# Linear attention and adaptive convolution on 8 cores: keys projected to token-major, with an fp32 sum over tokens

**Profiler page.** One profiled execution on the slowest core, in us unless ns is written; L12 is line 12 of the kernel. 1 busy time (PEld: TensorE's weight loads), 2 busy tenths in 40 slices (PEclk: granted clock), 3 DMA queues, 4 the chain that ended last, 5 costly groups with the idle time before them and its releaser, 6 DMA issues.

```text
span 416.0 us, 6114 instructions; the slowest of 8 cores (411.3 to 416.0 us)
## 1 busy us (share of the span) xinstructions
PE 353.8 (85%) x2046; PEld 303.4 (73%) x2046; DVE 317.8 (76%) x530; ACT 275.1 (66%) x491; POOL 266.8 (64%) x184
## 2 busy tenths in 40 slices
PE   0000089999999999999999997999999999999996
PEld 0000077799889989998998896777777788888885
DVE  3687676988888888888888885498884577777775
ACT  0300526999999999999999985479996344444441
POOL 2400002988898889888988984499996355444451
PEclk9999999999999999999999999699999999999999
DMA  7999967245345344433444354677571144544445
GB/s 206 317 345 345 345 196 190 76 153 133 122 127 154 102 137 143 152 110 118 154 151 115 117 151 134 197 226 279 165 228 63 58 197 202 202 193 182 186 199 203
DMA packets 24928, 73.57 MB, mean 177 GB/s; under 512 B 2624, under 2 KB 3008, under 8 KB 24640
## 3 DMA queue, kind: packets, MB, share of 16 engines
q1 hardware_dynamic: 24896, 73.17, 53.0%
HBM read 47.99 MB, written 26.21 MB: 178 GB/s over the span
## 4 chain that ended last, share of the span: by engine, by line
PE 79%; SPq 9%; DMA 6%; DVE 2%; ACT 2%; issue 1%; DVEq 0%; POOL 0%; ACTq 0%
PE PS L929 21%; PE PS L707 21%; PE PS L850 11%; SPq L257 9%; PE PS L725 6%; DMA x_sb<-x 4%; PE PS L757 3%; PE PS L766 3%; PE PS L758 3%; PE PS L745 3%; PE PS L759 3%; DMA xt<-q_dram 1%; PE PS L907 1%; PE PS L682 1%; DVE x_sb L1143 0%
## 5 line engine op out<-in xcount | busy, mean ns | idle before, releaser
L707 PE MATMUL PS<-xhl,wqk 128*128 128x512 f32 x384 | 104.7, 408 | 0.3 <-ACT wqk L506 0.3
L929 PE MATMUL PS<-xhl,e_hl 128*128 128x512 f32 (+1 forms) x378 | 84.7, 386 | 0.0
L929 PEld LDWEIGHTS PS<-xhl,e_hl 128*128 128x128 f32 x378 | 70.2, 188 | 14.3
L389 POOL TENSOR_TENSOR xt_hl<-xt,xt_hl 128x1024 fp32r<-128x1024 f32 x31 | 68.5, 2210 | 14.7 <-ACT xt_hl L534 14.7
L707 PEld LDWEIGHTS PS<-xhl,wqk 128*128 128x128 f32 x384 | 67.5, 189 | 12.0 <-issue 0.5
L460 POOL TENSOR_TENSOR xhl<-x_sb,xhl 128x512 fp32r<-128x512 f32 x32 | 41.9, 1309 | 48.6 <-ACT xhl L660 45.2
L396 POOL TENSOR_TENSOR work<-work,bn 128x512 f32<-128x512 f32 x32 | 58.5, 1827 | 21.3 <-DVE bn L1043 21.3
L660 ACT ACTIVATE xhl<-x_sb 128x512 fp32r<-128x512 f32 x62 | 39.0, 633 | 45.1 <-PE PS L929 45.1
L1184 DVE SCALAR_TENSOR_TENSOR x_sb<-PS,sm,x_sb 128x512 f32<-128x512 f32 (+1 forms) x65 | 46.0, 742 | 20.7 <-PE PS L929 20.6
L966 DVE BATCH_NORM_STATS2 bn<-x_sb 128x6 f32<-128x512 f32 x56 | 34.9, 682 | 15.2 <-DMA x_sb<-x 15.1
L685 PE MATMUL PS<-sm,group 128*128 128x2 f32 x2 | 0.6, 350 | 53.4 <-DVE sm L975 53.4
(11 more groups left out here) (217 smaller groups left out, 725.3 us busy)
## 6 DMA issues: line engine op xcount, KB each, us to landing
xt<-x_tok SPq DMA_DIRECT2D x32, 512.0 KB, 4.1
x<-x_sb SPq DMA_DIRECT2D x31, 512.0 KB, 2.7
x_sb<-x SPq DMA_DIRECT2D x12, 1024.0 KB, 21.8
q_dram<-work SPq DMA_DIRECT2D x32, 256.0 KB, 2.3
work<-q_dram SPq DMA_DIRECT2D x9, 512.0 KB, 4.9
x_sb<-x SPq DMA_DIRECT2D x7, 512.0 KB, 19.7
xt<-q_dram SPq DMA_DIRECT2D x7, 512.0 KB, 4.8
work<-se_w SPq DMA_DIRECT2D x4, 512.0 KB, 5.1
```

The lines of the kernel that those rows point to most:

```text
L389: gp.tensor_tensor(xt_hl[:, :, S1C:S1C + C], xt_v[:, g % 2, :, :], xt_hl[:, :, 0:C].bitcast(F32), ALU.subtract).then_inc(xtl_ready, 1)
L707: last = mm(dst, wqk[:, a, h, w * HID:(w + 1) * HID], xhl[:, g % 2, b, h, :], start=(n == 0), stop=(n == len(PARTS) * NH - 1))
L929: last = mm(final(n, o, cols), WS[:, a, h, o * P:(o + 1) * P], parts[:, b, h, cols], start=(h == 0 and m == 0), stop=(h == NH - 1 and m == ...
```

**Timings so far.**

- time, median of 2 runs: 416.84 us (415.98 to 417.69)
- the profiled execution's own time: 417.69 us
- its span on the slowest core (core 2): 416.0 us (cores: 411.3 to 416.0)
- TensorE matmul busy: 353.8 us, 85%
- TensorE weight load busy: 303.4 us, 73%
- VectorE (DVE) busy: 317.8 us, 76%
- ScalarE (ACT) busy: 275.1 us, 66%
- GpSimd (POOL) busy: 266.8 us, 64%
- chain that ended last: PE 79%, SP's queue 9%, DMA 6%
- key and query stage: about 62 to 263 us

**Task.**

```python
x = x + L0(_gn(x), qkv_w, conv_w, conv_b, gamma, beta)      # _gn: group norm, 32 groups
x = x + L1(_gn(x), w_conv, w_se1, w_se_out)

def L0(x, ...):                                             # HEADS 4, DIM_HEAD 32
    qkv = jnp.einsum('oc,bchw->bohw', qkv_w, x).reshape(B, 3, HEADS, DIM_HEAD, N)
    q, k, v = (qkv[:, 0], qkv[:, 1], qkv[:, 2])
    q = jax.nn.softmax(q, axis=-2) * scale                  # over the 32 of a head
    k = jax.nn.softmax(k, axis=-1)                          # over the 16384 tokens
    v = v / N
    context = jnp.einsum('bhdn,bhen->bhde', k, v)
    out = jnp.einsum('bhde,bhen->bhdn', context, q)
    y = jnp.einsum('oc,bchw->bohw', conv_w, out) + conv_b[None, :, None, None]
    y = (y - mean) * jax.lax.rsqrt(var + EPS)               # per channel over (h, w)
    return y * gamma + beta

def L1(x, ...):
    pooled = jnp.mean(x, axis=(2, 3))
    hid = jax.nn.silu(pooled @ w_se1.T)
    adapt = (hid @ w_se_out.T).reshape(B, O, C)
    return jnp.einsum('bihw,boi->bohw', x, w_conv + adapt)
```

**Patch.**

- Keys and queries of a chunk come from one token-major projection: 128 positions of x are the stationary side, the 256 columns of wqk the moving one, four tiles of six matmuls. transpose_k, transpose_q, copy_qc, copy_eT and low_e go.
- The maximum over tokens is taken per tile row by DVE (k_max), transposed, reduced, and the running maximum is transposed back to a row (k_row) that is subtracted from the keys on DVE before the exp. For chunk 0 these two transposes stand inside the projection of chunk 1.
- The sum over tokens (product_S) is four fp32 matmuls on the unsplit tokens; high_tokens and low_tokens go.
- x is centred with the group mean (NM) when it is split; so the split of chunks 0 and 1 comes after the statistics. One half of the low part is DVE's, the other POOL's.
- gram_q has the outer product of the sums of q taken off (ps_mu), so the variance of y comes from it alone; the mean is applied later, and A is taken from PSUM.
- The first query loads wait for other events and use six buffers; in the final convolution WS is made for half 1 first.

```diff
 
             for u in range(2):
                 sp.wait_ge(q_st[u], 16 * (NCH // 2 - 2))
-            sp.wait_ge(xtl_ready, NCH - 1)
+            sp.wait_ge(qk_ps, NCH - 1)
             load_queries(0)
-            sp.wait_ge(qt_ps, NCH)
+            sp.wait_ge(xl_ready, NCH - 1)
+            load_queries(2)
+            sp.wait_ge(S_ps, NCH - 1)
             load_queries(1)
+            spill(NCH - 3)
+            spill(NCH - 2)
             sp.wait_ge(S_ps, NCH)
-            load_queries(2)
...
+            def low(g):
+                pool.wait_ge(xm_ready, g)
+                pool.wait_ge(xh_ready, NH * g)
+                gp.tensor_tensor(xhl[:, g % 2, 1, 1, :], x_mid[:, g % 2, :], xhl[:, g % 2, 0, 1, :].bitcast(F32),
+                                 ALU.subtract).then_inc(xl_ready, 1)
+
...
+            def high(g, h):
+                if g >= 2:
+                    act.wait_ge(qk_ps, g - 1)
+                sc.activation(xhl[:, g % 2, 0, h, :], x_sb[:, g, h, :], ACT.Identity, bias=NM[:, h:h + 1]).then_inc(xh_ready, 1)
+
+            act.wait_ge(nm_ready, 1)
+            high(0, 0)
...
+            def centred(g):
+                if g >= 3:
+                    act.wait_ge(xl_ready, g - 2)
+                sc.activation(x_mid[:, g % 2, :], x_sb[:, g, 1, :], ACT.Identity, bias=NM[:, 1:2]).then_inc(xm_ready, 1)
 
             def exp_k(g):
                 u = g % 2
-                act.wait_ge(negmax_ready, g + 1)
-                if g >= 2:
-                    act.wait_ge(eT_ps, g - 1)
-                sc.activation(e_k[:, u, :], ps_k[u], ACT.Exp, bias=shifts[:, (g + 1) % 3, 0:1],
-                              accum_out=k_sum[:, :] if g == NCH - 1 else None).then_inc(ek_ready, 1)
+                act.wait_ge(k_shift, g + 1)
+                sc.activation(e_tok[:, u, :, :], e_tok[:, u, :, :], ACT.Exp).then_inc(ek_ready, 1)
...
+            def copy_row(g):
+                act.wait_ge(krow_ps, g + 1)
+                sc.activation(k_row, ps_krow, ACT.Copy).then_inc(krow_ready, 1)
+
+            centred(1)
+            high(1, 1)
+            high(1, 0)
             for g in range(NCH - 1):
+                if g + 2 < NCH:
+                    centred(g + 2)
+                    high(g + 2, 1)
                 if g >= 1:
...
+                    high_q(g - 1)
+                if g + 2 < NCH:
+                    high(g + 2, 0)
+                copy_row(g)
...
+                exp_q(g)
+                exp_k(g)
+                rescale(g)
+                if g >= 2:
+                    copy_qT(g - 2)
+
...
+            act.wait_ge(acc_done, NCH)
+            sc.activation(z_diag, ident[:, :], ACT.Copy, scale=acc[:, C:C + 1]).then_inc(zdiag_ready, 1)
             act.wait_ge(sT_ps, 1)
             sc.activation(sT[:, 0, :], ps_sT[0], ACT.Copy, scale=RR[:, 0:1]).then_inc(sT_act, 1)
-            copy_qT(NCH - 2)
+            copy_qT(NCH - 1)
 
...
+            def project(g, tiles=range(NT)):
+                if g >= 1:
+                    pe.wait_ge(xl_ready, g)
+                    pe.wait_ge(xl_dve, NH + g)
                 if g >= 2:
...
-                    pe.wait_ge(q_shift, g)
-                tokens_of(ps_qt, qc[:, g % 2, :]).then_inc(qt_ps, 1)
+                    pe.wait_ge(q_shift, g - 1)
+                    pe.wait_ge(k_shift, g - 1)
+                for t in tiles:
+                    n = 0
+                    for h in range(NH):
+                        if g == 0:
+                            pe.wait_ge(wh_ready, h + 1)
+                            pe.wait_ge(xl_dve, h + 1)
+                        for a, b in PARTS:
+                            if g == 0 and a == 1:
+                                pe.wait_ge(wl_ready, h + 1)
+                            last = mm(ps_qk[g % 2][:, t, :], xhl[:, g % 2, b, h, t * P:(t + 1) * P], wqk[:, a, h, :],
+                                      start=(n == 0), stop=(n == len(PARTS) * NH - 1))
+                            n += 1
+                if t == NT - 1:
...
+                    last.then_inc(qk_ps, 1)
+
+            def transpose_max(g):
+                pe.wait_ge(kmax_ready, g + 1)
+                transpose(ps_kmax, k_max, ident[:, :]).then_inc(kmax_ps, 1)
+
+            def row_of_max(g):
+                pe.wait_ge(negmax_ready, g + 1)
+                transpose(ps_krow, shifts[:, (g + 1) % 3, 0:1].to_broadcast([P, P]), ident[:, :]).then_inc(krow_ps, 1)
...
+            def product_S(g, tiles=range(NT)):
+                pe.wait_ge(ek_ready, g + 1)
+                pe.wait_ge(xt_in[g % 2], 16 * (g // 2 + 1))
+                if 1 <= g < NCH - 1:
                     pe.wait_ge(acc_done, g)
...
+                for t in tiles:
+                    last = mm(ps_S[g], e_tok[:, g % 2, t, :], xt_v[:, g % 2, t, :], start=(t == 0), stop=(t == NT - 1))
+                if t == NT - 1:
+                    last.then_inc(S_ps, 1)
 
...
+            project(0)
+            project(1, range(1))
+            transpose_max(0)
+            project(1, range(1, NT - 1))
+            row_of_max(0)
+            project(1, range(NT - 1, NT))
+            product_S(0)
+            pe.wait_ge(spread_ready, 1)
+            for h in range(NH):
+                ins = mm(ps_vbias, spread[:, h, :], wT[:, h, 2 * HID:3 * HID], start=(h == 0), stop=(h == NH - 1))
+            ins.then_inc(vbias_ps, 1)
+            transpose_max(1)
+            row_of_max(1)
+            for g in range(2, NCH - 1):
+                project(g)
+                if g == 2:
+                    transpose_max(2)
+                    product_S(1, range(NT - 1))
+                    row_of_max(2)
+                    product_S(1, range(NT - 1, NT))
+                    pe.wait_ge(vbias_ready, 1)
+                    gram_matrix(0)
+                    transpose_back(0)
+                    continue
+                gram_matrix(g - 2)
+                transpose_back(g - 2)
+                transpose_max(g)
+                product_S(g - 1, range(NT - 1))
+                row_of_max(g)
+                product_S(g - 1, range(NT - 1, NT))
...
+            project(NCH - 1)
...
+            transpose_max(NCH - 1)
+            product_S(NCH - 2, range(NT // 2))
+            row_of_max(NCH - 1)
+            product_S(NCH - 2, range(NT // 2, NT))
+            gram_matrix(NCH - 2)
             transpose_back(NCH - 2)
+            product_S(NCH - 1)
...
+            pe.wait_ge(mu_ready, 1)
+            transpose(ps_mu, mu[:, 0:1].to_broadcast([P, P]), ident[:, :]).then_inc(mu_ps, 1)
 
 
...
@@ -845,6 +797,8 @@
                 for h in range(NH):
...
+            def low_half(g, h):
+                v_.scalar_tensor_tensor(xhl[:, g % 2, 1, h, :], x_sb[:, g, h, :], NM[:, h:h + 1],
+                                        xhl[:, g % 2, 0, h, :].bitcast(F32), ALU.add, ALU.subtract).then_inc(xl_dve, 1)
+
             def low(g):
-                dve.wait_ge(xh_ready, g + 1)
-                v_.tensor_tensor(xhl[:, g % 2, 1, :, :], x_sb[:, g, :, :], xhl[:, g % 2, 0, :, :].bitcast(F32),
-                                 ALU.subtract).then_inc(xl_ready, 1)
+                dve.wait_ge(xh_ready, NH * g + 1)
...
+            v_.tensor_scalar(xhl[:, 0, 0, 1, :], x_sb[:, 0, 1, :], NM[:, 1:2], None, ALU.add)
+            dve.drain()
+            dve.wait_ge(xh_ready, 1)
+            for h in range(NH):
+                low_half(0, h)
...
             def maximum_k(g):
-                u = g % 2
-                dve.wait_ge(k_ps, g + 1)
-                v_.tensor_reduce(shifts[:, g % 3, 1:2], ps_k[u], axis=AXX, op=ALU.max, negate=True)
+                dve.wait_ge(qk_ps, g + 1)
+                v_.tensor_reduce(k_max, ps_k[g % 2].rearrange("p t c -> p c t"), axis=AXX, op=ALU.max).then_inc(kmax_ready, 1)
+
+            def heads_of(q):
+                return q.rearrange("p t (e d) -> p t e d", d=DH)
+
+            qm4 = qm[:, :].rearrange("p (t e) -> p t e", e=HEADS)
+
+            def maximum_q(g):
+                v_.tensor_reduce(qm4, heads_of(ps_q[g % 2]), axis=AXX, op=ALU.max)
+
+            def running_max(g):
+                dve.wait_ge(kmax_ps, g + 1)
+                v_.tensor_reduce(shifts[:, g % 3, 1:2], ps_kmax, axis=AXX, op=ALU.max, negate=True)
                 dve.drain()
                 if g >= 2:
                     dve.wait_ge(alpha_ready, g - 1)
                 v_.tensor_reduce(shifts[:, (g + 1) % 3, 0:1], shifts[:, g % 3, :], axis=AXX, op=ALU.min)\
                   .then_inc(negmax_ready, 1)
 
+            def shift_k(g):
+                dve.wait_ge(krow_ready, g + 1)
+                if g >= 2:
+                    dve.wait_ge(S_ps, g - 1)
+                v_.tensor_tensor(e_tok[:, g % 2, :, :], ps_k[g % 2], k_row[:, None, :].to_broadcast([P, NT, P]),
+                                 ALU.add).then_inc(k_shift, 1)
...
+            low(1)
             for g in range(NCH - 1):
...
                 maximum_k(g)
...
+                maximum_q(g)
+                running_max(g)
+                shift_q(g)
```

(69 more changed lines are left out.)

341 lines of the change are left out of this document (87 added, 254 removed).

**Forecast.** The prediction took TensorE to bound the changed stage, with DVE and ACT close behind. From 416.8 us it took 4.4 (loop), 1 (head) and 3.5 (tail) to reach 408 us, range 401 to 415 us.

**After the run.** The edit saved 0.6% of the run time.

The changed kernel took 415.5 us (median; 414.9 to 417.1), the kernel before, on the same chip, 417.9 us: ratio 0.994, 95% interval 0.992 to 0.997. That is about 2.4 us gained where 9 were forecast, just outside the range of 401 to 415 us. The profiled execution took 416.0 us.

A forecast was written before the change was run, and what follows sets the result against it.

The forecast's parts named there:

- The loop: Key and query loop: a chunk takes 5.85 us instead of 6.00, over 29 chunks 4.4 us gained.
- The allowance of 0.21 us for waiting on the maximum: Loop: added per chunk because the maxima's transpose has only 0.87 us of other TensorE work ahead of it.
- gram matrix: Loop, TensorE's part of one chunk: 0.47 us.
- transposes: Loop, TensorE's part of one chunk: eight transposes of about 0.79 us removed, four more take 0.40 us.
- the two small transposes: Loop, TensorE's part of one chunk: they add 0.20 us.
- the projection: Loop, TensorE: becomes 24 matmuls of 256 columns at 0.119 us, 2.87 us a chunk.
- the fp32 products: Loop, TensorE: four fp32 token products replace twelve, 1.70 us a chunk, 0.27 us more.
- DVE and ACT at 5.4 us a chunk: Loop: both lose work too, to about 5.4 us each, so they follow closely behind TensorE.
- The rival, a chain of handoffs for the maximum: Loop: waits between engines bring the period to 6.4 us, the time to 424 us; slower given 0.08.
- The head: Before the steady loop: centring waits for the mean, but fewer products for first chunks outweigh it, 1 us gained.
- The tail: Behind the loop: first query load starts earlier and the mean leaves the variance's path, 3.5 us gained.
- the 3.07 us wait for the query load: Tail, kernel before: ACT's first query copy waits 3.07 us for its load, making the scaling behind it late.

**Why the prediction was wrong.**

The main cause of the 2.4 us that were gained: TensorE bounds the key and query loop, before and after, and its work for one chunk went from 6.00 to 5.85 us. From the first projection to the last all 8 cores took 3.3 or 3.4 us less. The main cause why not 8.9 us but 2.4 came: behind the loop a new wait for a store (2.2 to 4.0 us) and a fall of TensorE's clock to half, which now cost time, took back what the tail was to bring and part of the loop's gain. With that wait taken away and TensorE's pauses filled, the kernel took 411.9 us where the changed one took 417.5 on the same chip.

Point by point:

- The loop, forecast at a period of 5.85 us for a gain of 4.4 us: right in that TensorE sets the period, and right in size, the latter in part by luck. The period was 5.85 us, which is 4.35 us over 29 periods. With three more matmuls in each of 28 chunks the loop grew by 9.8 us, 0.117 us for each, and TensorE has no wait there, so its own work set the period. The allowance of 0.21 us for waiting on the maximum was wrong in kind. No such wait shows; instead, and by luck to the same sum, the parts were each a little dearer than forecast. By starts: gram matrix 0.48, transposes 0.46 (0.40 forecast), the two small transposes 0.27 (0.20), the projection 2.88 (2.87) and the fp32 products 1.76 (1.70), in sum 5.85. The 2.88 is the projection's own step where added matmuls stood ahead of it (198.15 to 201.03 us); without them 3.07 us pass, of which 0.19 is taken as the end of the fp32 products and counted with them.
- DVE and ACT at 5.4 us a chunk, close behind TensorE: too high. They have 4.79 and 4.54 us. It changed nothing in the time.
- The rival, a chain of handoffs for the maximum that brings the period to 6.4 us: did not occur.
- The head, forecast at 1 us gained: wrong in sign. 0.85 us was lost. While the pipeline fills, TensorE waits on one core for the maximum (0.8 us), for the row of the running maximum (0.6) and for the exp (1.0); these waits are not in the steady chunks. Little other work stands between the steps of this chain while the first chunks run, though no run moved work there to show it. The forecast had counted products and not this chain, which it did see for the loop.
- The tail, forecast at 3.5 us gained: this step failed, and with it the sum. It was right that the query loads would come early and that ACT's wait for the first would shrink (at most 1.04 us on the 8 cores, 0.73 on the profiled one; 3.07 before on its profiled one). What it left out is that the loads and the stores share a queue: the change moved the store of chunk 29 from ahead of the query loads to behind three of them. On the profiled core, issued at 251.2 us behind loads issued from 247.4 on, it was over only at 258.1, with the core's DMA engines at full share from 252 us on (0.99 to 1.06 in windows of 2 us). ACT's copy of the last queries waited for it, 2.2 to 4.0 us on the 8 cores, and the copy of MT, the mean of q and the variance product stand behind that copy in order. With the loads put back late that wait went, but ACT's first query copy waited 3.67 us for its load instead on the worst of four cores, and the variance product came no sooner. With a buffer of its own for the last copy, three of four cores reached the variance product 1.0 to 2.5 us sooner. From the last projection to the final convolution the slowest core took 2.0 us more than before (76.5 to 78.6) where 3.5 less were forecast: 5.5 us of the miss.
- The clock, which the forecast put at nothing and did not speak of. TensorE paused 1.55 and 0.82 us on the profiled core, with few small matmuls around, and its granted clock fell from 1.00 to about 0.50, from 2.4 to 1.2 GHz; so it did on 7 of 8 cores, for 3.4 to 10.2 us. The fall is not tied to the store: two cores with the same wait for it (2.2 us) differ, as one lost the clock and one did not, and with the wait taken away alone it still fell on three of four cores. In the kernel before it fell on 5 of 8 cores too, but there POOL had no time to spare in the mixing stage (9.92 of 10 us busy), and the stage took 47.8 to 48.0 us on every core, with its first matmuls at half clock or not. After the change POOL starts on the low part of the third pair of chunks 4.7 us sooner (core 4); now the half-clock matmuls are late, POOL waits for their buffers (2.18 us for one cast), and 2.7 of the 4.7 us were given back by the end of mixing. The one core whose clock held took 45.5 us for the stage, the other seven 46.7 to 47.9. Of the two cores with the same store wait, the one that kept the clock was 2.9 us faster up to the final convolution (72.3 against 75.2 us). On the profiled core the clock fell once more behind the mixing stage; it took 12.6 us there where the slowest core of before took 9.7.
- A base misread: the 3.07 us wait for the query load, from which part of the 3.5 us came, was that of one core; on others it was 1.71, 2.21 and 4.01 us.

The account of the slowest core in the two profiles: first projection 0.2 us later, first to last 3.4 us shorter; last projection to the first mixing matmul 0.3 us longer (18.9 to 19.2); mixing 1.3 us shorter (48.0 to 46.7); behind it 3.0 us longer (9.7 to 12.6). That brings the first matmul of the final convolution 1.2 us forward, and the spans differ by 1.7 (416.0 and 414.3).

With both causes removed, the stretch behind the loop was about 3.2 us shorter than before on the slowest core (76.5 to 73.4 us, on two chips), so about as much as was forecast for the tail was to be had, and the change as it stood did not give it. That the sizes agree is partly luck, as most of it came in another place than forecast: as means over the cores, only 0.4 us up to the first mixing matmul and 2.3 us in the mixing stage (47.9 to 45.6). Part of this may be credited to the fillers, though the kernel before took the same time for that stage on cores whose clock had not fallen at all. What is not fully separated: how much of the 5.6 us is the store's and how much the clock's. By place, as means over the cores on one chip, 1.8 us were gained up to the variance product, where the store's wait stands, and 2.5 behind it. Alone, the buffer brought the variance product forward and the clock still fell on three of four cores; alone, the fillers held the clock on two of four cores and brought nothing forward. Neither has a whole time that can be compared.

Two pages of the Trainium skill bear on this. "DMA: Bandwidth & Descriptors", section "Queues, rings and completion order", says that descriptors of a ring are consumed in order on each SDMA engine and that the semaphore's increment lands only after every earlier write of that engine; the trace agrees, with the store issued at 251.2 us and waited for until 258.1 behind the loads. "TensorE: Matmul & The Clock Gate", section "What's actually happening", says that the array's clock is gated by how busy the PE has been and is 1.2 GHz when it has idled; the trace agrees, with a granted clock of 0.53 and then 0.50 (1.2 GHz) behind 4 us in which TensorE was busy for 1.89 us in pieces on the core where it was followed by windows, and 1.00 there once the wait was gone and the pauses filled.

**What to carry to other kernels.**

When loads are moved earlier, look up which store they now stand in front of, and who waits for that store: a transfer queue is shared, and an early load can be paid by a late buffer. When a stage is shortened, count the pauses of TensorE at its end again, since a stage that could hide half-clock matmuls behind a slower engine may no longer do so; a few small matmuls in the pauses, once the long wait is gone, brought more here than they cost. (They may cost some tenths: with buffer and fillers the variance product started 14.3 to 15.5 us after the last projection, with the buffer alone 13.9 to 14.3 on three of four cores of another chip.) Take a wait that carries a forecast from all cores, not from the profiled one.

**What the hardware showed that was not expected.**

- The clock fell with no single pause of TensorE above 1.6 us on the profiled core: 1.55 and 0.82 us with one matmul of 0.32 us between them. It fell again about 50 us later, behind the mixing stage, among small products and the kernel's own fillers, where the longest wait in the timeline is 0.41 us.
- A filler that is issued ahead of a long wait is not enough: with the store still waited for, the clock fell on two of four cores (0.61 from 264 to 268 us on one). With three short fillers and no store wait it was 1.00 from 256 to 268 us on the core looked at, and at least 0.996 as the mean of every core's whole profiled run, where it was 0.983 to 1.000 after the change.
- POOL's scaling of the queries (128x512, three operands on SBUF) took 1.90 us before the change, while DVE ran an operation with two SBUF inputs, and 1.05 us after it, with the same shape. Timelines of before (core 2) and after (core 3):

```profile
197.62 1.16 DVE L949 TENSOR_TENSOR xhl<-x_sb,xhl 128x1024 fp32r<-128x1024 f32 x1
197.78 1.90 POOL L396 TENSOR_TENSOR work<-work,bn 128x512 f32<-128x512 f32 x1 [0.43 <-DVE bn L1043]
```

```profile
194.48 1.05 POOL L390 TENSOR_TENSOR work<-work,bn 128x512 f32<-128x512 f32 x1 [1.81 <-DVE bn L1012]
```

  The difference, 0.85 us, is near the 1.00 us that was left of DVE's operation when POOL's began (198.78 less 197.78 us). No run moved that DVE operation alone, so this stays a reading of the timeline.
- An fp32 product of 258 columns costs TensorE 0.44 us (eight records for four products, 1.76 us in all), a 256-column one in fp32r 0.12 us: one in fp32 is a little dearer than the three in fp32r whose place it takes.
